# Attention score products moved from zero-padded copies to 32-row tiles, with unsplit maxima and paired value sums

## The edit

The padded copies, their DMAs and their clearing are gone. Both score products read the dense arrays on 32-row tiles, one head to a tile, each row tile writing a bank of its own. Scores come in two pieces of two heads, and each piece fills both score banks. The maxima are transposed unsplit, two transposes per group, and split after the transpose: ScalarE rounds, VectorE subtracts. Two groups of heads share one region for the sums over values: the values stand in the middle of a row of zeros, so that each group adds into columns of its own, and there are two evictions per sequence in place of four. The transposed scores take four banks in place of three, the small tasks one bank in place of two; the order of the tasks changes, and the scores run three groups ahead in place of two.

```diff
-    [[("pack_k1", 1)], [("project", -2)], []],
-    [[("pack_q0", 1)], [("pack_q1", 1)], [("values", 1), ("heads0", -1)]],
-    [[("heads1", -1)], [("split", 2)], []],
-    [[], [("mixed", -1)], [("pack_k0", 2)]],
+    [[("pack_q0", 1)], [("pack_k1", 1)]],
+    [[("heads", -1)], [("pack_q1", 1), ("values", 1)]],
+    [[("mixed", -1)], [("split", 2)]],
+    [[("project", -1)], [("pack_k0", 2)]],
 ]
...
-        q_pad = sb("q_pad", [P, 2, GROUPS, GROUP, L], F32R)
-        k_pad = sb("k_pad", [P, 2, GROUPS, GROUP, L], F32R)
-        v_ext = sb("v_ext", [P, 2, BLOCKS, HEADS, QUAD])
+        v_ext = sb("v_ext", [P, 2, BLOCKS, HEADS, V_WIDE])
         neg_max = sb("neg_max", [P, 2, BLOCKS, GROUP])
...
-        ps_st = ctx.enter_context(nc.psum_tensor("ps_st", [P, 3, 512], F32))
+        ps_st = ctx.enter_context(nc.psum_tensor("ps_st", [P, GROUP, 512], F32))
         ps_o = ctx.enter_context(nc.psum_tensor("ps_o", [P, 512], F32))
-        ps_m = ctx.enter_context(nc.psum_tensor("ps_m", [P, 2, 512], F32))
+        ps_m = ctx.enter_context(nc.psum_tensor("ps_m", [P, 512], F32))
...
-            return (g - 1 + LAG) % GROUPS, (g - 1 + LAG) // GROUPS
...
+            return (g + LAG - 1) % GROUPS, (g + LAG - 1) // GROUPS
...
-                        sp.dma_start(
-                            q_pad[SHIFT_ROW:SHIFT_ROW + 2, p, h, :, :].bitcast(F32).rearrange(
-                                "s j (k q) -> s (j k) q", k=BLOCKS),
-                            shift_t[:, h % 2, :].bitcast(F32)).then_inc(shift_landed[h], 16)
...
-                        for j in range(GROUP):
-                            r = slice(QUAD * j, QUAD * j + ROWS)
-                            sp.dma_start(k_pad[r, p, :, j, :].bitcast(F32), k_dense[r, p, :, :].bitcast(F32)).then_inc(k_pad_landed[p], 16)
...
-                        for j in range(GROUP):
-                            r = slice(QUAD * j, QUAD * j + ROWS)
-                            sp.dma_start(q_pad[r, p, :, j, :].bitcast(F32), q_dense[r, p, :, :].bitcast(F32)).then_inc(q_pad_landed[p], 16)
...
+                        for part, ready in enumerate((shift_rounded[h], shift_taken[h])):
+                            it.wait(ready, off)
+                            sp.dma_start(q_dense[SHIFT_ROW + part:P:QUAD, p, h, :].bitcast(F32),
+                                         shift_t[:, h % 2, part, :].bitcast(F32)).then_inc(shift_landed[h], 16)
...
-            pool.memset(k_pad[:].bitcast(F32), 0.0).then_inc(zeroed, 1)
-            pool.memset(q_pad[:].bitcast(F32), 0.0).then_inc(zeroed, 1)
             pool.memset(v_ext[:], 0.0).then_inc(zeroed, 1)
...
+            def round_shift(it, h, off):
                 it.wait(shift_made[h], off)
...
+                two_before(it, shift_landed, h, off, 2 * 16)
+                act.activation(shift_t[:, h % 2, 0, :], shift_columns, ACT.Copy).then_inc(shift_rounded[h], 1)
...
+                    if pair_of(g) and it.has(pair_of(g)[1]):
+                        m, off = pair_of(g)
+                        it.wait(pv_done[m], off)
+                        it.wait(made["heads"], off - 2)
+                        act.activation(out_t[:, it.ring(off), m, :], ps_o[:, 0:L], ACT.Copy).then_inc(out_t_ready[m], 1)
+                    for name, off in TASKS[g][0]:
+                        if it.has(off):
+                            task(it, name, off)
...
-                        take_shift(it, h, off)
+                        round_shift(it, h, off)
...
-                        it.wait(pv_done[(g + 2) % GROUPS], 0 if g >= 2 else -1)
-                        act.activation(probs[:, g % 2, :], ps_st[:].rearrange("p k f -> p (k f)"), ACT.Exp,
...
+                        act.activation(probs[:, g, :, :], ps_st[:, :, 0:L + P], ACT.Exp,
                                        scale=float(HEAD_DIM) ** -0.5).then_inc(exp_done[g], 1)
...
+            CHOICES = [[[0], [1]], [[2], [3]], [[4], [5]], [[6, 7], [8, 9]]]
+            def row_max(it, h, off, piece):
+                if not it.has(off):
+                    return
+                it.wait(s_done[h][piece], off)
+                if piece == 0:
+                    two_before(it, shift_made, h, off)
+                for k, cols in ((1, slice(0, L)), (0, slice(L, L + P))):
+                    last = nc.vector.tensor_reduce(out=neg_max[:, h % 2, k, 2 * piece:2 * piece + 2],
+                                                   in_=ps_s[:, :, cols], axis=AX.X, op=ALU.max, negate=True)
+                last.then_inc(max_done[h][piece], 1)
...
+            def split_shift(it, h, off):
+                if not it.has(off):
+                    return
+                it.wait(shift_rounded[h], off)
+                nc.vector.tensor_tensor(shift_t[:, h % 2, 1, :], shift_columns,
+                                        shift_t[:, h % 2, 0, :].bitcast(F32), ALU.subtract).then_inc(shift_taken[h], 1)
...
                 for g in range(GROUPS):
...
-                    for k in range(3):
-                        if it.has(off):
...
+                    row_max(it, h, off, 0)
+                    for name, toff in TASKS[g][0]:
+                        if it.has(toff) and name in ("heads", "project"):
+                            task(it, name, toff)
+                    for step in CHOICES[g][0]:
+                        choose(it, step)
+                    split_shift(it, *shift_group(g))
+                    row_max(it, h, off, 1)
+                    for step in CHOICES[g][1]:
+                        choose(it, step)
+                    for name, toff in TASKS[g][1]:
+                        if it.has(toff) and name in ("values", "split"):
+                            task(it, name, toff)
...
-                bank = ps_m[:, BANK_OF[name], :]
                 at = ORDER.index((name, off))
                 if it.b is None:
-                    before, boff = ORDER[(at - 2) % len(ORDER)]
-                    it.wait(taken[before], boff if at >= 2 else boff - 1)
...
             def turn_shift(it, g, h, off):
...
+                it.wait(max_done[h][0], off)
+                it.wait(max_done[h][1], off)
+                before, boff = back(h, off, 1)
+                it.wait(shift_taken[before], boff)
+                if g < 2:
+                    it.wait(out_t_ready[1], -1)
+                else:
+                    it.wait(out_t_ready[0], 0)
+                for k in range(BLOCKS):
+                    last = nc.tensor.transpose(shift_columns[:, k * P:(k + 1) * P], neg_max[:, h % 2, k, :], ident)
+                last.then_inc(shift_made[h], 1)
...
+            def scores(it, h, off, piece):
...
+                    before, boff = back(h, off, 1)
+                    it.wait(max_done[before][1], boff)
                 else:
-                    mm(bank, q_dense[:, p, h, P:L], k_pad[:, p, h, 2 * k - 2:2 * k, :], start=True, stop=False)
-                    last = mm(bank.rearrange("p (j t) -> p j t", t=L)[:, :, P:L], ident_bf[:], mask_bf[:, 0:2, :],
-                              start=False, stop=True)
-                last.then_inc(s_done[h][k], 1)
+                    it.wait(max_done[h][0], off)
+                for b in range(2):
+                    rows = slice(QUAD * (2 * piece + b), QUAD * (2 * piece + b + 1))
+                    mm(ps_s[:, b, 0:L], q_dense[rows, p, h, P:L], k_dense[rows, p, h, :], start=True, stop=False)
+                    mm(ps_s[:, b, L:L + P], q_dense[rows, p, h, 0:P], k_dense[rows, p, h, 0:P], start=False,
+                       stop=False)
+                for b in range(2):
+                    last = mm(ps_s[:, b, P:L + P], ident_bf[:], mask_bf[:], start=False, stop=True)
+                last.then_inc(s_done[h][piece], 1)
...
             def products(it, g):
...
-                if g == 0:
-                    it.wait_landed(q_pad_landed, 0, GROUP)
-                it.wait(shift_landed[g], 0, 16)
-                it.wait(exp_done[g - 1], 0 if g else -1)
-                for i in range(2):
-                    mm(ps_st[:, i, :], k_dense[:, p, g, 0:P], q_pad[:, p, g, 2 * i:2 * i + 2, :], start=True, stop=True)
-                mm(ps_st[:, 2, :], k_dense[:, p, g, P:L], q_pad[:, p, g, :, P:L], start=True,
-                   stop=True).then_inc(st_done[g], 1)
...
+                it.wait(shift_landed[g], 0, 2 * 16)
+                before, boff = back(g, 0, 1)
+                it.wait(exp_done[before], boff)
                 for k in range(BLOCKS):
                     for j in range(GROUP):
-                        cols = slice(j * L, (j + 1) * L) if k == 0 else slice(GROUP * L + j * P, GROUP * L + (j + 1) * P)
...
-                last.then_inc(pv_done[h], 1)
...
+                        rows = slice(QUAD * j, QUAD * (j + 1))
+                        out = ps_st[:, j, 0:L] if k == 0 else ps_st[:, j, L:L + P]
+                        last = mm(out, k_dense[rows, p, g, k * P:(k + 1) * P], q_dense[rows, p, g, k * P:L],
+                                  start=True, stop=True)
```

(180 more changed lines are left out.)

148 lines of the change are left out of this document (47 added, 101 removed).

## The program it belongs to

```python
qkv = x @ qkv_w.T + qkv_b                       # x: (32, 256, 128)
q, k, v = (split into 16 heads of 8)
att = einsum('bhqd,bhkd->bhqk', q, k) / sqrt(8)
att = softmax(where(causal, att, -inf))
out = einsum('bhqk,bhkd->bhqd', att, v)         # merged to (32, 256, 128)
x = layernorm(x + out @ out_w.T + out_b)
```

## Where the time went without the edit

| | before |
|---|---|
| median of 3 runs | 1194.1 us (1188.56 to 1196.29) |
| the profiled execution | 1195.76 us |
| its span | 1194.0 us |
| TensorE (PE) busy | 932.4 us, 78% |
| VectorE (DVE) busy | 802.6 us, 67% |
| ScalarE (ACT) busy | 577.1 us, 48% |
| GpSimd (POOL) busy | 553.4 us, 46% |
| stretch 300 to 317.58 us (attention): PE, DVE, ACT, POOL busy | 17.24, 16.01, 11.70, 7.24 us |
| stretch 640 to 1160 us (experts): PE, DVE, ACT, POOL busy | 354.93, 217.43, 148.01, 284.59 us |

### Profiler output for the unedited kernel

The page is one execution under the profiler, slowest core; times in us unless marked ns, Lnnn a source line. Parts: engine busy times, 40 slices in busy tenths (PEclk is TensorE's granted clock), DMA queues, the critical chain, the costliest instruction groups (busy, mean ns, idle before and its releaser), DMA issues. The chain is left out here.

```text
span 1194.0 us, 25312 instructions
## 1 busy us (share of the span) xinstructions
PE 932.4 (78%) x6888; PEld 702.9 (59%) x6889; DVE 802.6 (67%) x2314; ACT 577.1 (48%) x1244; POOL 553.4 (46%) x748
## 2 busy tenths in 40 slices
PE   3999999999999999999924877777777777777400
PEld 2566666666666666666512766667667666766300
DVE  3788899999999999999887444333334433443388
ACT  1566666666666666666665222222223222222186
POOL 5234334434434434434431455555555555555363
PEclk9999999999999999999966899988888888989855
DMA  2222222222222222222143111111111111111294
GB/s 92 55 71 65 57 62 68 55 59 68 55 59 68 59 55 70 60 56 65 39 175 121 34 42 36 39 40 35 37 40 37 37 37 39 36 37 40 57 255 136
DMA packets 87796, 76.00 MB, mean 64 GB/s; under 512 B 10096, under 2 KB 82544, under 8 KB 87376
## 3 DMA queue, kind: packets, MB, share of 16 engines
q1 hardware_dynamic: 78768, 56.32, 18.2%
q0 software_dynamic: 8704, 17.84, 5.3%
q10 hardware_dynamic: 288, 1.40, 0.3%
HBM read 32.01 MB, written 17.30 MB: 41 GB/s over the span
## 5 line engine op out<-in xcount | busy, mean ns | idle before, releaser
L346 POOL TENSOR_SCALAR_AFFINE_SELECT probs<-probs 128x512 f32<-128x512 f32 x256 | 156.3, 634 | 305.1 <-ACT probs L426 305.1
L568 DVE TENSOR_REDUCE neg_max<-ps_s 128x2 f32<-128x512 f32 (+1 forms) x384 | 258.0, 682 | 41.8 <-PE ps_s L685 24.1
L426 ACT ACTIVATE probs<-ps_st 128x1536 f32<-128x1536 f32 x128 | 185.8, 1452 | 59.9 <-PE ps_st L698 59.9
L1120 POOL DMA_INDIRECT picked_rows<-rows_out,idx x136 | 134.1, 986 | 160.8 <-ACT rows_out L1148 86.1
L1173 DVE COPY h_t<-ps_h 128x384 f32<-128x384 f32 x136 | 75.7, 557 | 173.3 <-PE ps_h L1256 85.6
L1114 POOL DMA_INDIRECT xg<-x_rows,idx x136 | 131.8, 969 | 81.8 <-DVE idx L1161 37.4
L1248 PE MATMUL ps_y<-w_sb,h_t 128*128 (+1 forms) x816 | 129.8, 300 | 45.7 <-DVE h_t L1173 31.1
L1248 PEld LDWEIGHTS ps_y<-w_sb,h_t 128*128 128x128 f32 (+1 forms) x816 | 119.6, 212 | 57.4 <-issue 56.6
L1139 ACT ACTIVATE act_a<-ps_a 128x352 f32<-128x352 f32 x136 | 63.0, 464 | 156.2 <-PE ps_a L1227 97.2
L684 PE MATMUL ps_s<-k_pad,q_dense 128*128 128x512 f32 x256 | 130.6, 510 | 8.3 <-DVE neg_max L568 8.2
L1148 ACT ACTIVATE rows_out<-ps_y 128x128 f32<-128x128 f32 x136 | 37.7, 277 | 177.1 <-PE ps_y L1248 83.0
(11 more groups left out here) (189 smaller groups left out, 2226.7 us busy)
## 6 DMA issues: line engine op xcount, KB each, us to landing
k_pad<-k_dense SPq DMA_DIRECT2D x128, 96.0 KB
q_pad<-q_dense SPq DMA_DIRECT2D x128, 96.0 KB
pick<-picked_rows SPq DMA_DIRECT2D x32, 256.0 KB, 3.6
xt_sb<-xt SPq DMA_DIRECT2D x32, 128.0 KB, 2.1
x_sb<-x SPq DMA_DIRECT2D x32, 128.0 KB, 2.1
x_rows<-y_all SPq DMA_DIRECT2D x8, 512.0 KB, 3.2
out<-normal SPq DMA_DIRECT2D x16, 256.0 KB, 2.2
w_raw<-w SPq DMA_DIRECT2D x2, 1408.0 KB, 7.2
```

The costliest lines, as they stand in the source:

```text
L346: last = pool.affine_select(out=part, in_=part, compare_op=ALU.is_ge, fill=0.0, base=0, pattern=[[0, GROUP], [1, P]], channel_multiplier=-1)
L426: act.activation(probs[:, g % 2, :], ps_st[:].rearrange("p k f -> p (k f)"), ACT.Exp, scale=float(HEAD_DIM) ** -0.5).then_inc(exp_done[g], 1)
L568: nc.vector.tensor_reduce(out=dst, in_=src, axis=AX.X, op=ALU.max, negate=True).then_inc(max_done[h][k], 1)
L1120: pool.indirect_dma_start(out=out_rows, out_offset=bass.IndirectOffsetOnAxis(ap=idx[:, it.ring(-2, IDX), 1:2], axis=0), in_=rows_out[:, it ...
```

## On the chip

New time over old: 1.087, so slower.

The changed kernel takes 1297.0 us (median of 10 runs, 1292.25 to 1301.3) against 1194.2 us for the kernel before, run beside it: a ratio of 1.087, 95% interval [1.085, 1.089]. The forecast was 1216 us, at most 1250. The profiled execution after took 1289.8 us, its span is 1288.0 us. One thing for reading the code: the ones that pick up the shift still stand in rows 24 and 25 alone, so it reaches only the first head of each group; that touches values and not the instructions or their time.

The account below looks back on a forecast made before the run. TensorE was taken to set the 17.6 us period per sequence; its work of 14.2 to 15.4 us plus 4.1 us waits gave 18.3 to 19.3, plus 23 to 55 us overall, 10 back: 1216 us, between 1165 and 1250.

Parts of the forecast that it names:

- TensorE's own work 14.2 to 15.4 us per sequence, from 15.8 before: Attention stage: row tiles and fewer head transposes, less a second maxima transpose, cut TensorE's work from about 15.8 us.
- the second score product: Per group on TensorE: three full-array products taking 0.76 us become eight matmuls on four row tiles, 0.35 to 0.45 us.
- 4.1 us of waits: Attention stage, per sequence: waiting added by score hand-over, single task bank, weighted sums and output eviction, together 4.1 us.
- The hand-over of the scores: Each piece fills both score banks, so the next waits for both reductions: some 1.25 us, partly covered, about 1.9 per sequence.
- The value projection behind the copy of the queries: Single task bank: the value projection waits for the pack_q1 copy behind a 1.45 us exponential, some 1.2 us.
- the output eviction: Attention stage: the single output eviction adds another 0.4 us of waiting per sequence.
- The value sums' wait for exponential and selects: Weighted sums of the second pair wait for the exponential and two 0.63 us selects, about 0.6 us.
- VectorE 2.5 us less per sequence: VectorE loses a cast and a subtraction per group, gains a wider subtraction: about 2.5 us less, but not the limit.
- 10 us back from the start and the tail: Kernel start and end: shorter 5.8 us cast, no 2.2 us wait for padded keys, shorter tail: 10 us back.
- The sum: TensorE work plus waits put at 18.3 to 19.3 us per sequence, plus 23 to 55 us over 32 sequences.
- The other side, 1159 us, by overlapping tiles and an earlier reduction: Attention period falls to 16.8 us through better tile overlap and earlier reductions: 1159 us; faster by over 1% given 0.25.

## Afterwards

### Why the forecast had the direction and not the size

**The main cause.** TensorE sets the period of the attention stage before and after, and in the changed kernel it waits 4.0 us of each sequence where it waited 0.3; 2.4 us of them are for VectorE's row maxima. Its own busy time fell only from 17.2 to 16.7 us per sequence (390.84 us for 22.75 sequences, 321.07 us for 19.25). Sum: 17.5 us before, 20.7 us after; over 32 sequences about +100 us, which is what lies between the first and the last exponential (556.4 against 656.6 us).

**Which part of the change.** The row-tiled scores in two pieces, put alone into the kernel before, cost 1.7%. With the new order of the tasks, the value sums of two groups together, the unsplit maxima and the scores three groups ahead added, still with two task banks and the padded second product, it is 9.1%: this is the main step, about 7.3% or 88 us. Nearly all of it is waiting: the period grows from 18.6 to 21.3 us, TensorE's waits from 0.8 to 3.4 us and its own work only from 17.7 to 17.9 us (whole sequences from 300 to 500 us); the wait for the maxima alone grows from 0.85 to 3.1 us. Going to one task bank takes it to 10.4%, and the row-tiled second product back to 8.7%. So neither the form of the scores nor the lost bank makes the result by itself. The lost bank is cheap in the new order alone: one task bank in the kernel before cost 9.8%.

**How it works.** Each piece of scores fills both banks, so TensorE needs other work while VectorE takes the maxima, 1.0 us for two reductions and 1.59 us from the mask's issue to the next scores. In the old order the value sums of a group (0.79 us) stand with a task behind the last piece of every group; with the two-piece scores put into that order, 2.00 us pass from the mask to the next scores, all of them filled. The change moves all value sums between the two pieces of a group, and in three groups of four leaves only a task of 0.5 to 1.0 us behind the second piece. The waits moved with them: with the two-piece scores in the old order all lie between the two pieces, in the changed kernel all lie behind the second. This reading comes from the traces: moving the value sums back was not tried, and how the 7.3% divides between order, pairing, unsplit maxima and the third group ahead stays open (two groups ahead, tried with the padded products, made it slower, 11.1% in place of 9.1%). A second part was shown by a run: VectorE does the layer-norm statistics before one of these reductions, and moving them behind a later one gave 18.6 us back.

**Point by point.**

- *TensorE's own work 14.2 to 15.4 us per sequence, from 15.8 before*: the step that failed. It was busy 17.2 us before and 16.7 us after. The period of 17.6 us with next to no waiting already said that 15.8 us left out 1.4; that alone is some 45 us over 32 sequences, of the 81 us between the forecast and the time. The saving of 0.5 us is within what was forecast (0.4 to 1.6), but is made up otherwise. Taken from start to start, listed waits left out, the second score product fell from 3.1 to 1.4 us per sequence, a little more than estimated: eight matmuls of row tiles start at 312.15 and the scores behind them at 312.44, 0.29 us for the group where the padded ones took 0.76. The first score product on row tiles gave only 0.25 us (5.3 to 5.05). Against this the transposes of the maxima went from 0.4 to 1.2 us and the small tasks, head transposes aside, from 4.7 to 5.65; neither was in the sum at that size. A part of it is the end of a matmul in front of a wait, which stands whole there: the last matmul of a pack takes 0.28 us, where 0.12 to 0.21 us pass to the next one when work follows. At 0.07 to 0.16 us for each of six waits that is 0.4 to 1.0 us per sequence (an estimate from these durations, and ends of matmuls are modelled). The rest was not traced to a cause.
- *4.1 us of waits*: 4.0 measured, from other sizes, so that the sum came out is partly luck. The hand-over of the scores cost 2.4 us (1.9 forecast), since it takes 1.59 us and not 1.25, and longer behind the statistics. The value projection behind the copy of the queries cost 0.7 (1.2), the output eviction 0.3 (0.4). The value sums' wait for exponential and selects (0.6) did not appear among the waits. Not foreseen was the output projection's wait for VectorE to split the next sequence's keys, 0.7 us.
- *VectorE 2.5 us less per sequence*: its busy time fell by 2.0, from 15.9 to 13.9 us. It bought nothing, as VectorE was not the limit before and TensorE waits only for its latency after.
- *10 us back from the start and the tail*: it was 6.2. The first scores do come 10.25 us earlier, and the cast took 1.16 us in place of 5.8. But from there to the first exponential 20.0 us pass where 9.2 did, so that it starts 0.6 us later; what follows the attention's last exponential is 6.8 us shorter. That the scores run further ahead explains little of it (first exponential at 35.7 us with two groups ahead, 36.1 with three, both with padded products and two task banks); with one task bank in the latter it was 39.6. These are single traces.
- *The sum*: 14.2 to 15.4 and 4.1 make 18.3 to 19.5 us, not 19.3, and the terms (plus 23 to 55 us, 10 back) have their middle at 1223 us, not at 1216. Both are small beside the 45 us.
- *The other side, 1159 us, by overlapping tiles and an earlier reduction*: the tiles do overlap and VectorE does have room, but the next scores still wait for the reductions of the last ones, so neither shortens the period.

The Trainium skill says in "TensorEngine Tiling (Array Packing)", section "PSUM Bottleneck", that tiling speeds TensorE up and leaves the emptying of PSUM as it was, which may then be the limit. The trace agrees: the reductions still take 0.68 us for 512 columns, and the 2.4 us of waits are for them.

### What to carry to other kernels

Before adding up savings, make the sum reproduce the period of the kernel as it stands; a remainder of 1.4 us per round in the old kernel stays a remainder in the new one. When two steps share all banks of a buffer, count for each hand-over what TensorE still has to do after the last write and what the reader has to do first: work that stands behind the other piece does not fill it. Where a chain has several such hand-overs, lifting one can pass most of its wait to the next (here 13.8 us of task waits went and 11.6 us of waits for the maxima came), so a part's price in one order says little about its price in another.

### What the hardware showed beside this

**A cast stands while GpSimd clears.** In the kernel before the cast of the selectors takes 5.82 us and a cast of 128 columns 1.90; after, 1.16 and 0.21. VectorE at the start, before, and GpSimd in the same stretch:

```profile
9.85 5.82 DVE L448 CAST sel_r<-sel_f 128x2048 fp32r<-128x2048 f32 x1
15.59 1.90 DVE L449 CAST ident_bf<-cst 128x128 bf16<-128x128 f32 x1
```

```profile
7.67 6.92 POOL L333 MEMSET q_pad<- 128x8192 f32 x1
14.53 2.88 POOL L334 MEMSET v_ext<- 128x2048 f32 x1
```

One clearing ends at 14.59 and the cast 1.08 us later, the next ends at 17.41 and the small cast at 17.49: as if each cast waited for a whole clearing and then ran at about the length that it has after (1.16 and 0.21 us; GpSimd's ends are rough). The Trainium skill has this in "SBUF — State Buffer", section "🔬 SBUF: two separate sides": GpSimd and some instructions of VectorE share a pair of ports that one instruction holds to its end. The trace agrees in the 5.82 us.

**Row tiles run at once.** The eight matmuls of a group, 1536 columns together, take 0.29 us where the three full-array ones of 1536 columns took 0.76 (each from its first start to the next operation's). With the two transposes in front, which take 0.13 us before padded products and 0.30 before row tiles, it is 0.59 us, against 1.00 for padded products in the new order. "Tiles operate independently" is the sentence of the Trainium skill, "TensorEngine Tiling (Array Packing)", section "Key Properties"; the trace agrees: four tiles gave 2.6 times for the matmuls and 1.7 times with the transposes.
